# The router of a switch layer moved into the stage of the scan's inputs, and the step sizes' softplus spread over the experts

## What was changed

The router's operations move into the block of `scan_inputs`: the logits ahead of the first chunk, the choice of expert behind the first copy of xs on VectorE, the counting matmuls behind the first chunk on TensorE, and the places behind the second copy of xs. The scan's weights are loaded in layer 0. GpSimd clears only the padding of xs. The experts' rows are read back inside this stage, ahead of the last store of B. In `switch_experts` the softplus, clip and product run in four pieces of 128 x 1024 between the pairs of experts, and several loops are unrolled.

```diff
+    TE = TILES * ES
...
             for c in range(NCH):
                 sp.wait_ge(bcopied, c + 1)
                 sp.dma_start(b_rows[:, c * CH:(c + 1) * CH], brow[:, c % 2, :]).then_inc(bstored[c % 2], 16)
+                if c == NCH - 2:
+                    sp.wait_ge(sent, 16 * TILES)
+                    sp.dma_start(t.rows[:], dispatch[0:DUMP, :].rearrange("(e p) d -> p e d", p=P)).then_inc(t.rows_loaded, 16)
             for e in range(2):
                 sp.wait_ge(bstored[e], 16 * NCH // 2)
             sp.wait_ge(loaded, ALL)
+            sp.wait_ge(t.rows_loaded, 16)
 
...
-            return bass.ds(c * CH + (c // 2) * (TAPS - 1) + tap, CH)
+            first = c * CH + (c // 2) * (TAPS - 1) + tap
+            return slice(first, first + CH)
...
+            def count():
+                pe.wait_ge(hotd, 1)
+                flat = hotb[:].rearrange("p i e -> p (i e)")
+                nc.tensor.matmul(ps[:, DTB, 0:TE], tri[:], flat, start=True, stop=True)
+                nc.tensor.matmul(ps[:, DTB, TE:2 * TE], ones[:], flat, start=True, stop=True).then_inc(counted, 1)
+
+            pe.wait_ge(g.const, CONSTANTS)
+            for i in range(TILES):
+                mm = nc.tensor.matmul(ps[:, CV, i * ES:(i + 1) * ES], g.xnT[:, i * P:(i + 1) * P], wr[:], start=True, stop=True)
+            mm.then_inc(product, 1)
             pe.wait_ge(loaded, ALL)
-            pe.wait_ge(cleared, 1)
-            with pe.Fori(0, NCH) as c:
-                here = bass.ds(c * CH, CH)
-                pe.wait_ge(xsc, c)
+            for c in range(NCH):
+                here = slice(c * CH, (c + 1) * CH)
+                if c:
+                    pe.wait_ge(xsc, c)
                 for k in range(G):
                     mm = nc.tensor.matmul(ps[:, XS + k, :], win[:, k, :], g.xnT[:, here], start=True, stop=True)
                 mm.then_inc(xsd, 1)
-                pe.wait_ge(dpc, c)
+                if c:
+                    pe.wait_ge(dpc, c)
                 for k in range(G):
                     mm = nc.tensor.matmul(ps[:, RES + k, :], win[:, G + k, :], g.xnT[:, here], start=True, stop=True)
                 mm.then_inc(resd, 1)
                 pe.wait_ge(xsc, c + 1)
-                pe.wait_ge(cvc, c)
+                if c:
+                    pe.wait_ge(cvc, c)
+                else:
+                    pe.wait_ge(cleared, 1)
+                    pe.wait_ge(ve, 1)
                 for k in range(G):
                     for tap in range(TAPS):
                         mm = nc.tensor.matmul(ps[:, CV + k, :], convk[:, k, tap, :], xs[:, k, at(c, tap)],
                                               start=(tap == 0), stop=(tap == TAPS - 1))
                 mm.then_inc(cvd, 1)
                 pe.wait_ge(cvc, c + 1)
-                pe.wait_ge(dtc, c)
-                pe.wait_ge(bcopied, c)
-                pe.wait_ge(bcs, c * 5)
+                if c:
+                    pe.wait_ge(dtc, c)
+                    pe.wait_ge(bcopied, c)
+                    pe.wait_ge(bcs, c * 5)
+                if c == 1:
+                    pe.wait_ge(placed, 2)
                 for k in range(G):
                     nc.tensor.matmul(ps[0:DTR, DTB, :], wxdt[:, k, :], t.uT[:, k, here], start=(k == 0), stop=(k == G - 1))
...
                 for k in range(G):
                     mm = nc.tensor.matmul(ps[:, RES + k, :], wdt[:, k, :], dtraw[:, 0, :], start=True, stop=True)
                 mm.then_inc(dpd, 1)
+                if c == 0:
+                    count()
 
...
+            act.wait_ge(lessd, 1)
+            nc.scalar.activation(ex[:], less[:], ACT.Exp).then_inc(expd, 1)
             act.wait_ge(loaded, ALL)
...
-                act.wait_ge(dpd, c)
+                if c:
+                    act.wait_ge(dpd, c)
                 nc.scalar.copy(dtraw[:, 0, :], ps[0:DTR, DTB, :]).then_inc(dtc, 1)
...
         def _(pool):
+            nc.gpsimd.memset(xs[:].rearrange("p g (b t) -> p g b t", b=B)[:, :, :, 0:TAPS - 1], 0.0).then_inc(cleared, 1)
             nc.gpsimd.memset(zero_rows[:], 0.0).then_inc(zeroed, 1)
-            nc.gpsimd.memset(xs[:], 0.0).then_inc(cleared, 1)
             pool.wait_ge(table_cleared, 16 * ES)
+            pool.wait_ge(routed, 1)
             for i in range(TILES):
                 nc.gpsimd.indirect_dma_start(dispatch, bass.IndirectOffsetOnAxis(ap=r.scatter[:, i:i + 1], axis=0),
                                              g.xn[:, i, :], None).then_inc(sent, 16)
...
         def _(dve):
-            dve.wait_ge(loaded, ALL)
-            with dve.Fori(0, NCH) as c:
-                here = bass.ds(c * CH, CH)
-                n = c * 5
+            done = Count(ve)
+
+            def then(instruction):
+                done.inc(instruction)
+                done.wait(dve)
+            wide = lambda a: a[:, :, None].to_broadcast([P, TILES, ES])
+
+            def copy_xs(c):
                 dve.wait_ge(xsd, c + 1)
                 nc.vector.tensor_copy(xs[:, :, at(c)], ps[:, XS:XS + G, :]).then_inc(xsc, 1)
+
+            def choose():
+                for i in range(TILES):
+                    done.inc(nc.vector.max(top8[:, i, :], logit[:, i, :]))
+                done.wait(dve)
+                nc.vector.tensor_tensor(less[:], logit[:], top8[:, :, 0:1].to_broadcast([P, TILES, ES]), ALU.subtract).then_inc(lessd, 1)
+                for i in range(TILES):
+                    done.inc(nc.vector.max_index(idx8[:, i, :], top8[:, i, :], logit[:, i, :]))
+                done.wait(dve)
+                then(nc.vector.tensor_copy(idxf[:], idx8[:, :, 0]))
+                then(nc.vector.tensor_tensor(hot[:], iota[:, None, :].to_broadcast([P, TILES, ES]), wide(idxf), ALU.is_equal))
+                nc.vector.tensor_copy(hotb[:], hot[:]).then_inc(hotd, 1)
+
+            def place_rows():
+                dve.wait_ge(counted, 1)
+                nc.vector.tensor_copy(tot[:], ps[:, DTB, TE:2 * TE].rearrange("p (i e) -> p e i", e=ES)).then_inc(placed, 1)
+                dve.wait_ge(placed, 1)
+                then(nc.vector.tensor_tensor_scan(upto[:].rearrange("p e i -> p (e i)"), restart.rearrange("p e i -> p (e i)"),
+                                                  tot[:].rearrange("p e i -> p (e i)"), 0.0, ALU.mult, ALU.add))
+                then(nc.vector.tensor_tensor(upto[:], upto[:], tot[:], ALU.subtract))
+                nc.vector.tensor_tensor(place[:], ps[:, DTB, 0:TE].rearrange("p (i e) -> p i e", e=ES),
+                                        upto[:].rearrange("p e i -> p i e"), ALU.add).then_inc(placed, 1)
+                dve.wait_ge(placed, 2)
+                then(nc.vector.tensor_tensor(place[:], place[:], hot[:], ALU.mult))
+                then(nc.vector.tensor_reduce(loc[:], place[:], AX.X, ALU.add))
+                then(nc.vector.tensor_scalar(valid[:], loc[:], CAP + 0.5, None, ALU.is_lt))
+                then(nc.vector.tensor_scalar(loc[:], loc[:], float(CAP), -1.0, ALU.min, ALU.add))
+                then(nc.vector.scalar_tensor_tensor(row[:, 0], idxf[:], float(CAP), loc[:], ALU.mult, ALU.add))
+                then(nc.vector.tensor_tensor(row[:, 1], row[:, 0], token[:], ALU.subtract))
+                then(nc.vector.tensor_tensor(row[:, 2], row[:, 1], valid[:], ALU.mult))
+                then(nc.vector.tensor_tensor(row[:, 3], row[:, 2], token[:], ALU.add))
+                nc.vector.tensor_copy(r.scatter[:], row[:, 3]).then_inc(routed, 1)
+                then(nc.vector.tensor_copy(r.gather[:], row[:, 0]))
+                dve.wait_ge(expd, 1)
+                then(nc.vector.tensor_reduce(total[:], ex[:], AX.X, ALU.add))
+                then(nc.vector.reciprocal(total[:], total[:]))
+                then(nc.vector.tensor_tensor(r.factor[:], total[:], valid[:], ALU.mult))
+                dve.wait_ge(routed, 1)
+
+            dve.wait_ge(g.const, CONSTANTS)
+            dve.wait_ge(product, 1)
+            then(nc.vector.tensor_copy(logit[:], ps[:, CV, 0:TE].rearrange("p (i e) -> p i e", e=ES)))
+            dve.wait_ge(loaded, ALL)
+            copy_xs(0)
+            choose()
+            for c in range(NCH):
+                here = slice(c * CH, (c + 1) * CH)
+                n = c * 5
                 dve.wait_ge(prd, c + 1)
                 nc.vector.tensor_copy(t.bc[:, here], ps[0:96, BCB, :]).then_inc(bcs, 1)
                 dve.wait_ge(bcs, n + 1)
@@ -1158,6 +1264,10 @@
                 dve.wait_ge(dpd, c + 1)
                 nc.vector.tensor_scalar(t.delta[:, 0, here], ps[:, RES, :], bdt[:, 0:1], 0.0, ALU.add, ALU.min)
                 nc.vector.tensor_scalar(t.delta[:, 1, here], ps[:, RES + 1, :], bdt[:, 1:2], 0.0, ALU.add, ALU.min).then_inc(dpc, 1)
+                if c + 1 < NCH:
+                    copy_xs(c + 1)
+                if c == 0:
+                    place_rows()
             dve.wait_ge(dpc, NCH)
 
 
...
-        t.weights = {n: s.sb(n, list(W[n].shape), BF16 if n == "seln" else F32)
```

(141 more changed lines are left out.)

## The program it belongs to

```python
def _L1_attn_ref(x, W_in, conv_k, conv_b, W_x, W_dt, b_dt, A_log, D, W_out):
    xz = x @ W_in
    xs, res = jnp.split(xz, 2, axis=-1)
    xc = jax.lax.conv_general_dilated(xs, conv_k, ...) + conv_b      # 4 taps, 2 groups
    u = jax.nn.silu(xc)
    dbc = u @ W_x
    dt_raw, Bm, Cm = dbc[..., :64], dbc[..., 64:80], dbc[..., 80:]
    delta = jnp.clip(jax.nn.softplus(dt_raw @ W_dt + b_dt), 0.001, 0.1)
    A = -jnp.exp(A_log)
    # h = exp(delta*A)*h + delta*u*B over the 1024 steps, y = h . C
    return (y + u * D) * jax.nn.silu(res) @ W_out

def _L1_ffn_ref(x, Wg, w1, w2):
    gate = jax.nn.softmax(xr @ Wg, axis=-1)
    idx = jnp.argmax(gate, axis=1)
    onehot = jax.nn.one_hot(idx, E, dtype=jnp.int32)
    loc = jnp.sum((jnp.cumsum(onehot, axis=0) - 1) * onehot, axis=1)
    valid = loc < C                                                  # C = 128 rows per expert
    dispatched = jnp.zeros((E, C + 1, d)).at[idx, jnp.minimum(loc, C)].set(xr)[:, :C]
    h = jax.nn.relu(jnp.einsum('ecm,emf->ecf', dispatched, w1))
    expert_out = jnp.einsum('ecf,efm->ecm', h, w2)
    return (expert_out[idx, jnp.minimum(loc, C - 1)] * (gates_s * valid)[:, None]).reshape(x.shape)
```

## The kernel as it stood

| what | us |
|---|---|
| median of 3 runs | 1827.74 (1824.66 to 1828.13) |
| the profiled execution, time / span | 1823.6 / 1821.8 |
| router stage, first matmul to last index | 347.95 to 364.79 |
| scan inputs, first matmul to last clamp of the step sizes | 369.39 to 448.86 |
| experts, first table load to last copy | 449.35 to 496.83 |
| scan, first table load | 498.86 |
| counting matmuls L1391, L1392 | 0.39, 0.42 |
| a scatter on GpSimd, and the gap behind it | 0.97, 0.30 |

### Its profile

How to read it: one execution, slowest core, us unless ns; L and a number is a source line. 1 busy time by engine, 2 the same in 40 slices (tenths; PEclk the granted TensorE clock), 3 DMA queues, 4 the chain that set the end, 5 groups by cost and what they waited for, 6 DMA issues and landing times. The chain is left out here.

```text
span 1821.8 us, 29866 instructions
## 1 busy us (share of the span) xinstructions
PE 1309.9 (72%) x9162; PEld 711.4 (39%) x9162; DVE 1204.6 (66%) x2854; ACT 772.7 (42%) x1812; POOL 513.1 (28%) x431
## 2 busy tenths in 40 slices
PE   2357871277756566645785987867999999998997
PEld 2135650222722222321224842224555555555433
DVE  4677877622389999858772557766666666666423
ACT  0015540012323233125782258834666666666232
POOL 0545558040076666313551016521000000000000
PEclk9999995589989899857897989888999999999998
DMA  5141101111631220053223523101010000100100
GB/s 182 55 186 36 30 25 40 45 48 29 212 113 74 69 79 36 12 159 65 69 53 102 151 67 65 40 16 61 20 27 17 27 24 15 27 19 21 41 1 23
DMA packets 105243, 108.48 MB, mean 60 GB/s; under 512 B 16007, under 2 KB 85159, under 8 KB 104423
## 3 DMA queue, kind: packets, MB, share of 16 engines
q1 hardware_dynamic: 97991, 92.76, 17.3%
q0 software_dynamic: 7168, 14.69, 2.8%
HBM read 67.42 MB, written 31.59 MB: 54 GB/s over the span
## 5 line engine op out<-in xcount | busy, mean ns | idle before, releaser
L741 DVE TENSOR_REDUCE negmax<-ps 128x1 f32<-128x1024 f32 (+7 forms) x256 | 184.1, 749 | 65.4 <-PE ps L664 37.9
L707 ACT ACTIVATE probs<-ps,negmax 128x1024 f32<-128x1024 f32 (+7 forms) x256 | 187.7, 739 | 40.9 <-DVE negmax L741 40.4
L1774 ACT ACTIVATE probs<-masked,negmax 128x256 f32<-128x256 f32 (+1 forms) x256 | 143.9, 562 | 135.1 <-DVE negmax L1840 130.1
L1276 POOL TENSOR_TENSOR drive<-du,b_spread 128x1024 f32<-128x1024 f32 x64 | 150.3, 2352 | 175.1 <-DMA b_spread<-b_rows 107.9
L1226 PE MATMUL ps<-read,ident 128*128 128x512 f32 x256 | 128.5, 625 | 49.1 <-DVE read L1302 49.1
L664 PE MATMUL ps<-Q,K 128*128 128x512 bf16 (+3 forms) x384 | 121.1, 373 | 53.2 <-ACT probs L707 40.2
L1298 DVE TENSOR_TENSOR_SCAN state<-ps,drive 128x1024 f32<-128x1024 f32 x64 | 146.3, 2286 | 5.4 <-POOL drive L1276 5.4
L1702 PE MATMUL ps<-ident,probs 128*128 128x128 f32 x640 | 121.2, 287 | 31.0 <-ACT farT L1782 30.5
L1261 ACT ACTIVATE ps<-delta,A 128x1024 f32<-128x1024 f32 x64 | 71.6, 1118 | 163.9 <-DVE state L1298 163.8
L804 POOL MEMSET combT<- 128x2048 bf16 x1 | 1.8, 1805 | 457.2 <-POOLq L1582 457.2
L1840 DVE CUSTOM_DVE_ANT_0 masked<-ps,mask 128x256 f32<-128x256 f32 (+1 forms) x256 | 121.8, 476 | 1.2 <-PE ps L1689 1.2
(11 more groups left out here) (321 smaller groups left out, 2799.0 us busy)
## 6 DMA issues: line engine op xcount, KB each, us to landing
b_spread<-b_rows SPq DMA_DIRECT2D x32, 512.0 KB, 3.5
dispatch<-zero_rows SPq DMA_DIRECT2D x17, 512.0 KB, 7.2
xb<-dispatch SPq DMA_DIRECT2D x34, 256.0 KB, 3.2
results<-yo SPq DMA_DIRECT2D x34, 256.0 KB, 2.4
w<-in_L_w SPq DMA_DIRECT2D x32, 256.0 KB, 3.8
VR<-V SPq DMA_DIRECT2D x256, 32.0 KB, 1.9
qk_parts<-parts SPq DMA_DIRECT2D x8, 384.0 KB, 2.7
Q<-qk_parts SPq DMA_DIRECT2D x48, 64.0 KB
```

Source lines behind the costliest of these rows:

```text
L707: nc.scalar.activation(probs[:, u % PR, jt * P:T], src, ACT.Exp, bias=negmax[:, u % PR:u % PR + 1], accum_out=total[:, u % PR:u % PR + 1]) ...
L741: nc.vector.tensor_reduce(negmax[:, u % PR:u % PR + 1], src, AX.X, ALU.max, negate=True).then_inc(mx, 1)
L1276: nc.gpsimd.tensor_tensor(drive[:, n % 2, k, :], t.du[:, k, b * T:(b + 1) * T], bsp[:, n % RING, :], ALU.mult).then_inc(drived, 1)
L1774: nc.scalar.activation(probs[qt % 2][h][:, 0:m], masked[h][:, 0:m], ACT.Exp, bias=negmax[:, u:u + 1], scale=-1.0, accum_out=total[:, u:u + ...
```

## A guess before measuring

One engine after another sets the pace: VectorE's chain in the router stage, TensorE in the input stage. Terms 16.0 + 6.0 + 1.6 - 0.8 - 1.5 give 21.3 us less: 1806 us, range 1798 to 1814.

## Measured

The kernel now needs 1.3% less time.

The changed kernel takes 1802.99 us, the median of 4 runs (1798.72 to 1805.63), against 1826.2 us (1823.95 to 1828.13) before. The ratio is 0.9871 with a 95% interval of 0.9851 to 0.9891: 23.2 us less. The profiled execution took 1803.92 us, its span is 1801.9 us.

A forecast was written before the change was run, and what follows sets the result against it.

The forecast's parts named there:

- the start of the input stage: From the router's logits to the first projection: projections follow the router's matmuls directly, 16.0 us earlier than before.
- the expert stage: Expert stage of the second layer: 6.0 us gained on rows, 1.6 on a copy, 1.5 lost to softplus pieces.
- The router fits in VectorE's hole: Input stage: expert choice and places, about 5 us each, fit into VectorE's nearly 13 us of standstill per chunk.
- 0.8 for the counting matmuls: Input stage: two counting matmuls add 0.4 us each to TensorE, 0.8 us lost in the sum.
- the wait for the experts' rows: Start of the expert stage: TensorE's 9.06 us wait; with rows there, transposes start at about 450, 6.0 us earlier.
- a copy's wait: Expert stage: the 1.57 us wait for the copy behind the large multiplication into du goes, counted as 1.6 us.
- the softplus pieces: Expert loop: ScalarE's pieces of about 0.9 us and two 1.28 us table loads between Relus lose 1.5 us.
- The slower side: Expert loop: pieces stall all eight pairs about 3.3 us each, 26 us against 22 gained, about 1832 us; chance 0.02.

## Looking back

### Why the prediction was right, and which terms were off

The main cause of the 23.2 us: VectorE's router chain no longer stands between two TensorE stages. With the router run ahead of the projections in an otherwise unchanged copy of the new kernel, TensorE waited 11.0 us between logits and first projection, the second layer took 409.26 us instead of 398.55, and the whole 1815.68 us instead of 1802.99: 12.7 of the 23.2 us.

- **The time.** Forecast were 1806 us, 1798 to 1814; measured 1802.99. The forecast gain of 21.3 us is close to the 20.7 us by which the second layer became shorter in the profiles (419.21 to 398.55). That it is so close is in part luck, since errors of opposite sign cancel: against the forecast the start of the input stage gained 1.4 us less, its four chunks of 512 tokens 2.45 us more, and the expert stage 1.7 us less. The medians differ by 23.2; the rest is within what untouched layers vary from execution to execution.
- **The start of the input stage: right, a little too large.** Forecast 16.0 us, measured 14.6 from first logits matmul to first projection (21.44 to 6.82). The place of the projection was exact: it follows the logits without a gap. But the logits ran at a granted clock of 0.50 in the profile after and at 0.66 in that of before, and took 6.82 us instead of 5.40, which is the missing 1.4. With the router ahead of the projections 16.42 us passed: so of the 14.6 us some 9.6 are VectorE's chain, and 5.0 the stage boundary and the long clearing of xs, which were not told apart. The chain gives all its 9.6 us only because the scan's weights are loaded in layer 0: loaded at the head of this stage they made the projection wait 4.35 us and start 9.68 us after the first logits matmul, 2.9 later.
- **"The router fits in VectorE's hole": right.** The forecast put the choice of expert and the row places, about 5 us each, under the first two convolutions. VectorE still idles 7.89 us in the first chunk and 7.11 in the second, and the scatters end at 402.96 us, 28 us before the stage does. The four chunks even became 1.65 us shorter, where I had added 0.8 for the counting matmuls. From the start of the first of those to the next projection only 0.23 us pass, and the step from one chunk's last projection to the next shrank from 18.96, 18.90 and 18.88 us to 18.46, 18.56 and 18.46. The change unrolled this loop; that this is the reason was not tried alone.
- **The expert stage: right in direction, its loop mis-sized.** Forecast were 6.0 us for the wait for the experts' rows and 1.6 for a copy's wait, less 1.5 for the softplus pieces that ScalarE puts between the Relus: 6.1 us. Measured are 4.4 (47.97 to 43.59). The first two terms held: the transposes of the rows start 0.5 us after the last step-size clamp instead of 7.1, and since they run quicker too (2.44 us instead of 3.38) the first expert matmul came 7.5 us earlier; the wait of 1.57 us is gone. But the loop behind it, to the last copy of the experts' output, grew from 36.25 to 39.38 us. The pieces cost 2.1 us, not 1.5: one wait of 0.85 us for a Relu, and 1.25 us at the end, where VectorE does its last clip and product before it copies out the last two experts, which the forecast had at nothing. It also had at nothing that the waits for weights inside the loop rise from 3.3 to 4.2 us and that TensorE's busy time in it rises by 1.7 us, from 31.02 to 32.72. The loop's first 4.5 us ran at a granted clock of 0.50, with 18 matmuls done, where the first 4.4 us of before had 1.00 and 39 matmuls. Together 2.1 + 0.9 + 1.7 - 1.6 = 3.1 us.
- **The wait for the rows was partly covered.** The weights of the first four experts were landing during it. With the rows read late in the new kernel the first expert matmul came 7.45 us later, but the last copy only 5.5 us later. The other 2.0 us are 1.0 less waiting for weights, the 0.85 us for the Relu, and 0.2 of busy time. The slow clock is no part of it: that loop began at 0.50 too, as it did in every changed kernel, each profiled once; why the loop of before began at 1.00 stays open.
- **Two parts that need each other.** With the rows early and the softplus whole, the stage took 47.28 us; with the softplus in pieces and the rows late, 49.06; with neither 47.97; with both 43.59. Reading the rows early alone lets the first expert matmul start 7.6 us earlier, but the loop loses 6.9 us again: 3.03 us of waiting for the first Relu behind the whole softplus, and 3.8 us of TensorE's busy time, at a mean granted clock of 0.91 where the loop of before had 1.00.
- **The slower side did not come.** As the worst case the forecast had 3.3 us of stall in each of the eight expert pairs, 26 us in all. The table loads took 1.28 us and fell, with one exception, into time in which TensorE had work.

What stays open: with the rows late the median rose by 10.1 us, while its layer is only 3.9 us longer in the profile; most of the rest lies in untouched layers there.

### What to carry to other kernels

A chain on one engine between two stages of another was worth nearly its full length here (9.6 of 11.0 us; the other 1.4 went to slower logits), since it fits into a hole of the next stage, but what it hid must move with it: here the weight loads, which would have cost 3 us. Before pricing a wait that goes away, list what lands during it: with the rows early 2.0 of 7.5 us were given back, half of it in waits for weights. Where work is spread over a loop, price it on every engine that gets a share, and at the loop's end too: here VectorE's last piece cost 1.25 us, more than the one wait for ScalarE. And where two engines hold up the same stage start, taking one of the two away gains almost nothing: 0.7 us for reading the rows early alone, 4.4 with the softplus in pieces as well.

### What the runs showed of the hardware that was not expected

The same 16 logits tiles took 5.0 to 6.8 us up to the first projection, with no change in their code. Two answers over just that stretch, of the changed kernel and of a copy that leaves out the later experts' weights, whose code is the same up to there (stretch, its length, busy time and count of PE, PEld, DVE, ACT and POOL, granted clock as a share of 2.4 GHz, DMA share, GB/s; the last two lines split the copy's stretch):

```profile
346.68:353.50 6.82, 6.82 (x33) 6.82 (x33) 0.00 (x0) 1.25 (x1) 0.20 (x2) 0.50 0.40 117
```

```profile
347.65:352.69 5.04, 5.04 (x32) 5.04 (x33) 0.00 (x0) 1.25 (x1) 0.21 (x2) 0.69 0.38 112
347.65:349.50 1.85, 1.85 (x17) 1.85 (x17) 0.00 (x0) 1.25 (x1) 0.21 (x2) 1.00 0.24 71
349.70:352.69 2.99, 2.99 (x15) 2.99 (x16) 0.00 (x0) 0.00 (x0) 0.00 (x0) 0.50 0.49 144
```

At 0.50, that is 1.2 GHz, for the whole stretch the logits are 1.8 us longer than where the clock stood at 2.4 GHz for the first 1.9 us. In both kernels TensorE had done the same 16 transposes of the normalization before and then stood idle for 1.14 us. In the copy the clock had risen during the last of the transposes (their mean is 0.54, in the changed kernel 0.50), and it fell again within the logits while TensorE was busy: 17 matmuls took 1.85 us, the last 15 took 2.99. The Trainium skill, "TensorE: Matmul & The Clock Gate", section "Part 1: The HAM clock gate", says that how many matmuls run slow at a start varies from run to run of one kernel; these rows agree, in that the same code had more slow matmuls in one kernel's profile than in the other's.

A change of ScalarE's table cost 1.28 us and no more: in the changed kernel's expert stage the Relu that starts at 443.56 us lasts 0.60, the table load follows at 444.17, and Exp starts at 445.47. The Trainium skill, "ScalarE: Activation LUTs", section "What ACT_TABLE_LOAD costs", gives about 1283 ns for the load and about 1380 ns for a drain besides; the load agrees, the drain does not show in this trace.
